# DLRM tower on one core: one more gathered group turned through HBM, and other work between all quarters of the gram products

**Trace summary.** One profiled execution on the slowest core, in us unless ns is written; L12 is line 12 of the kernel. 1 busy time (PEld: TensorE's weight loads), 2 busy tenths in 40 slices (PEclk: granted clock), 3 DMA queues, 4 the chain that ended last, 5 costly groups with the idle time before them and its releaser, 6 DMA issues.

```text
span 366.0 us, 14312 instructions
## 1 busy us (share of the span) xinstructions
PE 336.4 (92%) x6240; PEld 305.5 (83%) x6240; DVE 249.0 (68%) x653; ACT 198.2 (54%) x347; POOL 247.1 (68%) x260
## 2 busy tenths in 40 slices
PE   0878778999999999999899989999899999999996
PEld 0877667998899878997799877998789988998886
DVE  5999796612999169970989439990799619991220
ACT  3799514954169341973249441792419632693432
POOL 5878777777777777777777777777777777760000
PEclk9999989999999999999999999999999999999999
DMA  6985622242233732546243542547234462432100
GB/s 236 392 295 141 202 54 58 56 122 56 59 110 109 220 79 81 147 134 187 58 113 109 171 127 56 139 136 213 57 96 118 129 179 60 111 108 95 27 2 2
DMA packets 31295, 44.32 MB, mean 121 GB/s; under 512 B 7309, under 2 KB 20621, under 8 KB 31234
## 3 DMA queue, kind: packets, MB, share of 16 engines
q1 hardware_dynamic: 23042, 26.63, 21.6%
q0 software_dynamic: 8192, 16.79, 18.7%
HBM read 37.10 MB, written 6.30 MB: 119 GB/s over the span
## 4 chain that ended last, share of the span: by engine, by line
PE 82%; POOL 9%; issue 5%; ACT 1%; DMA 1%
PE flip_ps L478 39%; PE gram_ps L500 12%; PE mlp_ps L529 12%; POOL emb L440 9%; PE mlp_ps L538 8%; PE flip_ps L458 4%; PE mlp_ps L531 4%; PE pairs_ps L511 2%; DMA emb<-tbl,idx 1%; PE mlp_ps L548 1%; DMA idx<-ids_by_sample 0%; ACT marks L835 0%; ACT marks L842 0%; ACT feats L779 0%; ACT hT L807 0%
## 5 line engine op out<-in xcount | busy, mean ns | idle before, releaser
L440 POOL DMA_INDIRECT emb<-tbl,idx x256 | 246.9, 965 | 80.1 <-issue 64.9
L478 PE MATMUL flip_ps<-marks,hi 125*128 125x256 f32 x688 | 170.3, 289 | 14.9 <-DVE lo L730 11.2
L722 DVE TENSOR_SCALAR marks<-id_cols,row_no 125x256 fp32r<-125x256 int16 x569 | 176.1, 384 | 9.6 <-PE flip_ps L478 6.5
L478 PE MATMUL flip_ps<-marks,lo 125*128 125x256 f32 x688 | 166.3, 283 | 0.1
L478 PEld LDWEIGHTS flip_ps<-marks,hi 125*128 125x128 f32 x688 | 131.4, 191 | 17.5 <-issue 9.8
L478 PEld LDWEIGHTS flip_ps<-marks,lo 125*128 125x128 f32 x688 | 131.7, 191 | 0.3 <-issue 0.3
L687 DVE STREAM_TRANSPOSE dots<-gram_ps 128x864 f32<-128x864 f32 (+1 forms) x32 | 25.2, 826 | 92.3 <-PE gram_ps L500 92.3
L807 ACT ACTIVATE hT<-mlp_ps,b_sb 128x256 f32<-128x256 f32 (+1 forms) x54 | 24.3, 450 | 89.3 <-PE mlp_ps L531 46.0
L500 PEld LDWEIGHTS gram_ps<-feats 128*27 128x27 f32 x4096 | 43.4, 105 | 26.4 <-issue 23.2
L500 PE MATMUL gram_ps<-feats 128*27 128x27 f32 x4096 | 52.2, 193 | 8.7 <-issue 8.3
L835 ACT ACTIVATE marks<-id_cols,row_no 125x256 fp32r<-125x256 int16 x119 | 50.3, 505 | 0.8 <-PE flip_ps L478 0.8
(11 more groups left out here) (27 smaller groups left out, 108.9 us busy)
## 6 DMA issues: line engine op xcount, KB each, us to landing
spilled<-staged SPq DMA_DIRECT2D x24, 256.0 KB, 2.3
landed<-spilled SPq DMA_DIRECT2D x96, 64.0 KB
emb<-tbl,idx POOLq DMA_INDIRECT x256
id_cols<-ids_in_pairs SPq DMA_DIRECT2D x6, 640.0 KB
feats<-small_rows SPq DMA_DIRECT2D x5, 512.0 KB, 6.4
id_cols<-ids_in_pairs SPq DMA_DIRECT2D x4, 256.0 KB, 5.7
dense_sb<-dense_columns SPq DMA_DIRECT2D x4, 256.0 KB, 8.7
w1p_sb<-w_pairs SPq DMA_DIRECT2D x1, 702.0 KB
```

Source lines behind the costliest of these rows:

```text
L440: nc.gpsimd.indirect_dma_start(emb[:, v, (f - 1) * P:f * P], None, tables[order[f - 1]][:, :], bass.IndirectOffsetOnAxis(ap=idx[:, t, orde ...
L478: last = nc.tensor.matmul(flip_ps[:, m % FLIP_BANKS, 2 * (s % 2):2 * (s % 2) + 2, :], part[s][0:R[s], half * x + c, :], marks[0:R[s], MARK ...
L722: last = nc.vector.tensor_scalar(marks[0:R[s], MARKS_AT[h] + c, :], id_cols[0:R[s], s, :], row_no[0:R[s], s, half * x + c:half * x + c + 1 ...
```

**Starting point.**

- median of 3 runs: 369.54 us (368.71 to 371.61)
- the profiled execution: 368.48 us, its span 366.0 us
- PE busy: 336.4 us (92%)
- PE weight loads busy: 305.5 us (83%)
- VectorE (DVE) busy: 249.0 us (68%)
- ScalarE (ACT) busy: 198.2 us (54%)
- GpSimd (POOL) busy: 247.1 us (68%)
- granted PE clock: 0.995 of full speed, mean

**Reference program.**

```python
e = jnp.stack([tbl_0[ids[:, 0]], tbl_1[ids[:, 1]], ..., tbl_25[ids[:, 25]]], axis=1)   # 2048 x 26 x 128
combined = jnp.concatenate([dense_features[:, None, :], e], axis=1)                    # 2048 x 27 x 128
interactions = jnp.einsum('bfd,bgd->bfg', combined, combined)
z = jnp.concatenate([dense_features, interactions[:, _TRIU_I, _TRIU_J]], axis=1)       # 128 + 351
h = jnp.concatenate([z, dense_features], axis=1)                                       # 607
h = jnp.maximum(h @ W_top1 + b_top1, 0.0)                                              # 512
h = jnp.maximum(h @ W_top2 + b_top2, 0.0)                                              # 256
y = h @ W_top3                                                                         # 1
```

**Modification.** Group 2 of the even tiles 4 to 14 is also turned through HBM (three of four groups in even tiles, two in odd). In PE's order, layer 3 moves from behind the last quarter of an even tile to between its quarters 2 and 3; in the odd tile the first looked-up table of the next pair moves ahead of quarter 1, and its second one to between quarters 1 and 2. The first pair is reordered in the same manner. Marks for the next pair are made before VectorE lays out the even tile, from a part of the id columns that is loaded earlier, and ScalarE's copies follow the new order. The pace of the gathers (`places_of`) is adapted as well.

```diff
--- before.py
+++ after.py
@@ -20,9 +20,9 @@
 SLOTS = 3
 PACE_LEAD = 0.9
 FIRST_BY_HBM = 4
-BY_HBM = 2
+BY_HBM = (3, 2)
 STAGED = 2
-LANDED = 2 * BY_HBM
+LANDED = 4
 MARKED_BY_ACT = (6, 7, 12, 13, 18)
 LATER_BY_ACT = (11, 14, 18)
 FIRST_ORDER = ("L0", "L1", "F0", "L2", "F1", "F2", "L3", "F3", "L4")
@@ -199,10 +199,12 @@
 
 
         def by_hbm(t, k):
-            return t >= FIRST_BY_HBM and k < BY_HBM
+            return t >= FIRST_BY_HBM and k < BY_HBM[t % 2]
 
         def through(t, k):
-            return BY_HBM * (t - FIRST_BY_HBM) + k
+            return sum(BY_HBM[e % 2] for e in range(FIRST_BY_HBM, t)) + k
+
+        moved = [(t, k) for t in range(FIRST_BY_HBM, tiles) for k in range(BY_HBM[t % 2])]
 
         def flips_of(t):
             return [k for k in range(GROUPS) if not by_hbm(t, k)]
@@ -215,20 +217,20 @@
         def kept(t, k):
 
 
-            place_of = (0, 3, 1, 2) if by_hbm(t, 0) else (0, 1, 2, 3)
+            place_of = ((0, 2, 3, 1), (0, 3, 1, 2))[t % 2] if by_hbm(t, 0) else (0, 1, 2, 3)
             return GROUPS * (t // 2) + place_of[k] + 1
 
         turns = []
         for i in range(pairs):
             if i == 0:
                 turns += [("look", 0, int(w[1])) if w[0] == "L" else ("flip", 0, int(w[1])) for w in FIRST_ORDER]
-                turns += [("flip", 1, k) for k in range(GROUPS)]
+                turns += [("flip", 1, 0), ("flip", 1, 1), ("flip", 1, 2), ("look", 1, 0), ("flip", 1, 3)]
                 continue
             if i == 1:
-                turns += [("look", i, 0), ("look", i, 1), ("flip", 2 * i, 0), ("flip", 2 * i, 1), ("look", i, 2)]
+                turns += [("look", i, 1), ("flip", 2 * i, 0), ("flip", 2 * i, 1), ("look", i, 2)]
                 turns += [("flip", 2 * i, 2), ("look", i, 3), ("flip", 2 * i, 3), ("look", i, 4)]
             else:
-                turns += [("look", i, 0), ("look", i, 1), ("flip", 2 * i, 2), ("look", i, 2)]
+                turns += [("look", i, 0), ("look", i, 1), ("look", i, 2)]
                 turns += [("flip", 2 * i, 3), ("look", i, 3), ("look", i, 4)]
             turns += [("flip", 2 * i + 1, k) for k in flips_of(2 * i + 1)]
         turn_of = {what: m for m, what in enumerate(turns)}
@@ -294,10 +296,10 @@
             places += flips(even, 3) + [looks(h) for h in range(16, HALVES)] + part_of_layers(0)
             places += [piece(even, 0)] + flips(odd, 0) + part_of_layers(1) + [piece(even, 1)] + flips(odd, 1)
             places += [piece(even, 2)] + flips(odd, 2) + part_of_layers(2) + [piece(even, 3)] + flips(odd, 3)
-            places += part_of_layers(3) + part_of_layers(H1C) + [piece(odd, 0), piece(odd, 1)]
+            places += part_of_layers(3) + part_of_layers(H1C) + [piece(odd, 0)]
             following = [(s_looked, HALVES * (i + 1) + h + 1, 1.15) for h in range(4) if i + 1 < pairs]
-            places += following[0:2] + [piece(odd, 2)] + part_of_layers(H1C + 1) + [piece(odd, 3)]
-            return places + part_of_layers(H1C + H2C) + following[2:4]
+            places += following[0:2] + [piece(odd, 1)] + following[2:4] + [piece(odd, 2)]
+            return places + part_of_layers(H1C + 1) + [piece(odd, 3)] + part_of_layers(H1C + H2C)
 
         reached = []
         for i in range(pairs):
@@ -348,7 +350,8 @@
                 m = through(t, k)
                 if m >= LANDED:
 
-                    sp.wait_ge(s_kept[t % 2], kept(t - 2, k))
+                    e, n = moved[m - LANDED]
+                    sp.wait_ge(s_kept[e % 2], kept(e, n))
                 sp.wait_ge(s_spilled[m % STAGED], 16 * (m // STAGED + 1))
                 for b in range(QUADS):
                     sp.dma_start(
@@ -399,6 +402,8 @@
             sp.dma_start(w1p_sb[0:CHUNK, :, :], w1_pairs).then_inc(s_weights, 16)
             load_columns(1, columns_in(2), 2)
             for i in range(1, pairs):
+                if i + 1 < pairs:
+                    load_columns(i + 1, columns_in(0), 0)
                 if i >= 2:
                     store(i - 2)
                 if DENSE_PAIRS <= i + 1 < pairs and i % 2:
@@ -407,10 +412,11 @@
                     load_dense(i + 1, 2)
                 if i >= 2:
                     move(2 * i, 1)
+                    move(2 * i, 2)
                     move(2 * i + 1, 0)
                     spill(2 * i + 1, 1)
                 if i + 1 < pairs:
-                    load_columns(i + 1, slice(0, LOOKED_UP))
+                    load_columns(i + 1, slice(COLS, LOOKED_UP), 1)
                 if i >= 2:
                     land(2 * i + 1, 1)
                 if i + 1 < pairs:
@@ -561,10 +567,10 @@
                     gram(2 * i, 1)
                     layer(i - 1, 2)
                     gram(2 * i, 2)
+                    layer(i - 1, 3)
                     flip(odd, 2)
                     gram(2 * i, 3)
                     flip(odd, 3)
-                    layer(i - 1, 3)
                     return
                 layer(i - 1, 0)
                 gram(2 * i, 0)
@@ -584,14 +590,14 @@
 
                 layer(i - 1, H1C)
                 gram(2 * i + 1, 0)
+                look_up(i + 1, 0, (0,))
                 pair_rows(2 * i)
                 gram(2 * i + 1, 1)
-                look_up(i + 1, 0, (0,))
+                look_up(i + 1, 0, (1,))
                 gram(2 * i + 1, 2)
                 layer(i - 1, H1C + 1)
                 gram(2 * i + 1, 3)
                 third_layer(i - 1)
-                look_up(i + 1, 0, (1,))
 
             pe.wait_ge(s_zeroed, 1)
             last = pairs - 1
@@ -604,11 +610,12 @@
                         if w == "F0":
                             pe.wait_ge(s_ident, 16)
                         flip(0, int(w[1]))
-                    for k in range(GROUPS):
+                    for k in range(3):
                         gram(0, k)
                         flip(1, k)
-
+                    gram(0, 3)
                     look_up(1, 0, (0,))
+                    flip(1, 3)
                     gram(1, 0)
                     look_up(1, 0, (1,))
                     gram(1, 1)
@@ -628,7 +635,6 @@
                     look_up(1, 4)
                 else:
                     pair_rows(2 * i - 1)
-                    flip(2 * i, 2)
                     look_up(i, 2)
                     flip(2 * i, 3)
                     look_up(i, 3)
@@ -711,7 +717,7 @@
 
                 s, x = h // 2, h % 2
                 half = N_CHUNKS[s] // 2
-                if h == 0 or i <= 1 and h % (2 * COLS) == 0:
+                if h in ((0, 2 * COLS, 4 * COLS) if i <= 1 else (0, 2 * COLS)):
 
                     dve.wait_ge(s_cols[s // COLS], 16 * (i + 1))
                 g = HALVES * i + h
@@ -749,22 +755,27 @@
             for i in range(1, pairs):
                 if i >= 2:
                     lay_out(2 * i - 1)
-                for h in range(AHEAD, HALVES):
+                for h in range(AHEAD + 2 if i >= 2 else AHEAD, HALVES):
                     if h not in LATER_BY_ACT:
                         mark(i, h)
                     if i == 1 and h == AHEAD + 3:
                         lay_out(1)
                     if i >= 2 and h == 10:
                         block(2 * i, 1)
+                    if i >= 2 and h == 13:
+                        block(2 * i, 2)
                     if i >= 2 and h == 17:
                         block(2 * i + 1, 0)
                 if i >= 2:
                     block(2 * i + 1, 1)
-                lay_out(2 * i)
                 if i + 1 < pairs:
                     for h in range(AHEAD):
                         mark(i + 1, h)
+                lay_out(2 * i)
+                if i + 1 < pairs:
                     block(2 * i + 2, 0)
+                    mark(i + 1, AHEAD)
+                    mark(i + 1, AHEAD + 1)
             lay_out(tiles - 1)
 
         @block.scalar
@@ -824,7 +835,7 @@
                 s, x = h // 2, h % 2
                 half = N_CHUNKS[s] // 2
 
-                act.wait_ge(s_cols[s // COLS if i <= 1 else 0], 16 * (i + 1))
+                act.wait_ge(s_cols[s // COLS if i <= 1 else 1], 16 * (i + 1))
                 if i == 0:
                     act.wait_ge(s_rows, 16)
                 g = HALVES * i + h
@@ -899,7 +910,6 @@
                 else:
                     keep_pairs(2 * i - 1)
                     keep(2 * i, 0)
-                    keep(2 * i, 2)
                     mark_by_act(i, 14)
                     keep_looked(i, 2)
                     keep(2 * i, 3)
@@ -907,12 +917,12 @@
                     keep_looked(i, 3)
                     keep(2 * i, 1)
                     keep_looked(i, 4)
+                    keep(2 * i, 2)
                     activate(i - 1, range(0, 2))
                     keep(2 * i + 1, 0)
-                    activate(i - 1, range(2, 3))
+                    activate(i - 1, range(2, 4))
                     keep(2 * i + 1, 2)
                     keep(2 * i + 1, 3)
-                    activate(i - 1, range(3, 4))
                     keep(2 * i + 1, 1)
```

(2 more changed lines are left out.)

**Outcome.** The kernel now needs 2.6% less time.

| | before | after |
|---|---|---|
| median | 369.36 us (368.71 to 371.61, 4 runs) | 360.56 us (359.08 to 360.87, 4 runs) |
| the profiled execution | 368.48 us, span 366.0 us | span 358.7 us |

The ratio is 0.9743, its 95% interval 0.9694 to 0.9793: faster by 2.6%, 8.8 us. The medians in this document are over all runs; the ratios leave out runs more than 1.5% above the fastest of the same kernel.

What follows compares the result with a forecast made beforehand. TensorE (PE) was taken to bound the kernel wherever the change acts. 369.5 us - 2.6 (flips) - 4.5 (issue gaps) + 0.5 (ScalarE waits) = 362.9 us, range 359.5 to 367.5 us.

Steps and rivals of the forecast that it cites:

- That PE is the bound, and waits for nobody: From 60 us on, VectorE idles 92.3 us for gram products; PE waits only for "issue", 5.3 us around gram matmuls.
- The six flips, 2.6 us: Group 2 of even tiles 4 to 14 leaves PE: six flips, each four transposes of 0.44 us, saving 2.6 us.
- The gaps, most of 5.3 us gone, 4.5 us: PE's six "issue" gaps at gram matmuls, 5.3 us in all, mostly go as longer work fills such places: 4.5 us saved.
- where little work stands between two quarters: "Issue" gaps were placed where only a flip or three pair transposes separate gram quarters: 1.17 us even tile, 0.84 us odd.
- The two waits on ScalarE, 0.5 us: Added landed copy under layer 0, and two copies ahead of the odd gram, fit by 0.2 to 0.3 us; 0.5 us allowed.
- The rival, gaps that only move behind the next quarters: Gaps only move; ScalarE waits cost 4 to 5 us against 2.6 us saved, ending at 371.5 us; no separate chance given.

**Why the prediction was right, and where it was off.**

**The main cause of the outcome.** The kernel got 8.8 us faster (369.36 to 360.56 us) mainly because PE hardly stops any more at the starts of new blocks of 256 of its instructions. In the traces from 60 us on, the breaks of 0.19 us or more inside gram quarters fell from seven, 6.1 us in all, to one of 0.6 us. The kernel before runs two quarters with only a flip or three transposes between them, and passes them faster than the next block becomes ready; the new order puts a layer or a looked-up table there. With PE's order put back from the second pair on and the rest of the change kept, the kernel took 367.79 us against 360.56 us, and its trace had nine breaks, 8.4 us in all. With the new order kept and the six flips left on PE it took 364.66 us, with one break of 0.2 us.

**That PE is the bound, and waits for nobody: right.** VectorE took six more block transposes (30 instead of 24, 33.3 us instead of 26.7) and the waits on it did not enter the chain of work that ended last; it still idled 64.2 us for gram products.

**The six flips, 2.6 us: near it in the traces.** The span was 361.1 us with them on PE and 358.7 us without, 2.4 us, from one execution of each. By the medians of two separate groups of runs it is 364.66 - 360.56 = 4.1 us. With PE's order as before the change, the same flips and the earlier marks brought 0.6 us (368.35 to 367.79, the interval of the ratio reaching from 0.9916 to 1.0006). So how the 8.8 us divide between order and flips is known to about 2 us only.

**The gaps, most of 5.3 us gone, 4.5 us: right in kind, off in size.** The row that it was read from, 5.3 us in six, was too small: the weight loads of the same trace show seven breaks of 6.1 us in all, and one more stop, of 0.8 us, ahead of a layer. All but one of 0.6 us went. Not all of that was gained, as more of the unbroken quarters took 0.8 us or more (20 of 47 against 5 of 41, from tile 4 on), so that the quarters of those tiles fell by 3.0 us; those of the first four tiles fell by 2.2 us. These 5.1 us (57.1 to 52.0) and the 2.4 us above add up to 7.5 us, near the fall of the span, 366.0 to 358.7. That is in part chance: with the flips on PE and the new order the quarters took 51.2 us, 0.8 us less than in the changed kernel.

The forecast was a fall of 6.6 us, to 362.9 us. The median fell by 8.8 us; against the other two medians of the kernel before, 369.19 and 368.35 us, it is 8.6 and 7.8 us. So 1.2 to 2.2 us are missing. The 0.5 us for waits on ScalarE, which did not come, are one part (below); the other is the term for the gaps. It was sized from one execution, and gaps differ between executions at the same matmul: 0.54 and 0.19 us at one place, 0.24 and 1.95 us at another. That one execution (368.48 us) was not unusual, as 15 of 32 other runs of that kernel were quicker. How the missing time divides further is open.

**Its reason, "where little work stands between two quarters": half of it.** The gap does not stand at the short work. It stands inside a quarter, after 60, 34, 49 or 24 of its 64 weight loads, where a new block of 256 PE instructions begins. With a whole block of extra instructions ahead of the kernel before, five of its seven breaks came at the same counts; with half a block ahead none was at its old place. The times of these two runs, 368.43 and 368.04 us, do not differ beyond the noise, so it is the places that show this. Two breaks of the kernel before, after 60 and after 34 weight loads, are in the rows below: from the first to the second 4 + 4 + 8 + 8 + 64 + 3 + 34 = 125 weight loads pass, 250 instructions with their matmuls. The distances between the other breaks are 126 weight loads, 634 or 760, which is one, five and six blocks of about 127. What the short work decides is how soon the next block is needed: a quarter's 128 instructions take 0.63 us, while a look-up of one 1,000-row table takes 2.08 us for 32. A stop comes, then, where a block starts and mostly quarters lie just before it. A few such stops stand ahead of a layer or a flip that follows a quarter (0.8 us in the kernel before, 1.3 us with PE's order put back). The reordering removes the pairs of quarters, and the kernel then hardly minds where its blocks start: with half a block of instructions ahead it took 360.52 us and had no break inside a quarter from 60 us on.

Advanced Engine Details and Errata of the Trainium skill, section ISA Cache, states a "Cache line size: 16KB → 256 instructions". This case's traces agree: the instruction queue moved 49 packets and 0.80 MB, 16 KB each, and 49 x 256 = 12,544 is little more than the 12,480 matmuls and weight loads of the kernel before.

**How long a block takes.** The instruction queue of the kernel before, from 220.25 to 220.5 us, holds one such packet (packets, MB, share):

```profile
q8 instruction: 1, 0.02, 26.9%
```

and the timeline of weight loads there reads:

```profile
214.35 0.60 PEld L500 LDWEIGHTS gram_ps<-feats 128*27 128x27 f32 x60 [0.17 <-issue]
216.21 0.14 PEld L500 LDWEIGHTS gram_ps<-feats 128*27 128x27 f32 x4 [1.26 <-issue]
216.38 0.42 PEld L458 LDWEIGHTS flip_ps<-ident,emb 128*128 128x128 f32 x4
216.77 1.17 PEld L529 LDWEIGHTS mlp_ps<-xT,w1p_sb 117*128 117x128 f32 x6
217.96 0.41 PEld L531 LDWEIGHTS mlp_ps<-dense_sb,w1d_sb 128*128 128x128 f32 x2
218.39 1.70 PEld L538 LDWEIGHTS mlp_ps<-hT,w_sb 128*128 128x128 f32 x8
220.42 0.70 PEld L500 LDWEIGHTS gram_ps<-feats 128*27 128x27 f32 x64 [0.33 <-issue]
221.16 0.39 PEld L511 LDWEIGHTS pairs_ps<-ident,pair_dots 128*117 128x117 f32 x3
221.68 0.35 PEld L500 LDWEIGHTS gram_ps<-feats 128*27 128x27 f32 x34
222.97 0.31 PEld L500 LDWEIGHTS gram_ps<-feats 128*27 128x27 f32 x30 [0.94 <-issue]
```

PE goes on at 222.97, 2.5 us after the packet (by the trace it starts at 220.47). The same distance stands at all 29 such breaks of the seven traces from 60 us on: 2.2 to 2.9 us. The starts of blocks without a break bear it out. From 70 us on the seven traces have 294 starts of blocks, placed by the count of weight loads to within four of them. PE passed none of them sooner than 2.18 us after its packet had started. Stops of 0.4 us or more stand at 27 of the 82 that it reached within 3.0 us, and at none of the 212 that it reached later. That PE waits for the packet is inferred from these distances, not shown by taking the packet away.

How fast PE passes the whole block before is not what decides: in front of the 29 breaks that took 2.0 to 9.6 us, here 6.8 us (216.21 to 222.97). What decides is the stretch between the packet and the block's first instruction. Here it holds most of a quarter, three transposes and 34 weight loads of the next quarter, about 1.6 us of work, so PE stops. With a table looked up in between, 2.08 us more, it would be over 3 us, an estimate from these rows. The place whose break differed most between two traces had its packet at different times: at the break of 0.24 us in the kernel before it started 1.7 us after PE had entered the block before, and 3.4 us after that where the same break measured 1.95 us. Why a packet comes early or late was not settled.

**The two waits on ScalarE, 0.5 us: none.** The wait at the first gram quarter of an even tile, behind the added copy of a landed group, did not come: that copy was done 0.44 us before layer 0 ended (202.95 against 203.39). In the weight loads the profile names this copy as what ended the idle time:

```profile
203.32 0.89 PEld L506 LDWEIGHTS gram_ps<-feats 128*27 128x27 f32 x64 [0.33 <-ACT feats L675]
...
206.17 0.86 PEld L506 LDWEIGHTS gram_ps<-feats 128*27 128x27 f32 x64 [0.33 <-issue]
```

but the same 0.33 us stands before quarters that wait for no copy, and stood before them in the kernel before. It is how the step from a layer to a gram quarter looks, not a wait. The odd tile's first quarter, the other place, has the same 0.33 us behind its two copies; no wait of the weight loads for a landed copy was longer than 0.4 us.

**The rival, gaps that only move behind the next quarters: false, but for the last pair.** There, where the order was not changed, a gap of 0.64 us came up that the profiled execution of before did not have:

```profile
341.58 0.20 PEld L506 LDWEIGHTS gram_ps<-feats 128*27 128x27 f32 x6
342.41 0.58 PEld L506 LDWEIGHTS gram_ps<-feats 128*27 128x27 f32 x58 [0.64 <-issue]
```

With 24 transposes fewer ahead of it, its blocks start at other matmuls of it. In the trace with PE's order put back, where the transposes are gone too, a break stands at the same place, after 6 weight loads of that quarter.

**What to carry to other kernels.**

Where PE runs dense series of short matmuls, look for idle time named "issue" in the middle of a series, and count the weight loads from one such break to the next: about 126, or a multiple of 126 to 127, as in these traces, means that instruction blocks are the limit, not data or semaphores. Put long matmuls between the series, so that the instructions between a block's packet and its start take more than about 3 us, rather than shift the series. Shifting moved the breaks, and the kernel took 0.9947 of its time with half a block ahead and 0.9978 with a whole one, which do not differ beyond the noise. Long work between the series gained 1.2% with nothing else changed in what PE computes, and 2% where the flips were gone (367.79 to 360.56 us, two separate groups of runs). And do not size such gaps from one execution.

**What the runs showed of the hardware that was not expected.**

- The blocks of 256 PE instructions, 16 KB, make themselves felt in this stream of PE: stops of 0.2 to 2.06 us at their starts, and no block entered sooner than 2.18 us after its packet had started.
- Executions of one kernel scatter: 366.04 to 375.11 us for the kernel before (36 runs), 359.08 to 360.87 us after (four runs), but 363.29 to 367.46 us for the new order with the flips on PE (four runs), whose trace has hardly a gap. So the gaps are not shown to be the source of all of it.
- Most gram quarters without a break take about 0.67 us or 0.8 to 0.95 us from their first weight load to the next work, in every kernel that was run. Which of the two a quarter takes was not settled.
